# Relative-position attention: turned maxima behind a step's scores and value products, corner products over the full array, programs without loops

## The chip, the cores and the metric

One core of one Trainium2 chip runs the whole program. The metric is device microseconds of that core, from the start of the execution to its end; times are medians of several executions. A profiled execution gives the trace: every instruction of the engines TensorE (PE, with its weight loads as PEld), VectorE (DVE), ScalarE (ACT), GpSimd (POOL) and SyncE (SP) with start and duration, and the DMA transfers.

## The reference

The input is x, 2 x 2048 x 256 in fp32. The first half is self-attention with relative positions, 16 heads of 16, positions clipped at 20; the second half a mixture of experts. Only the attention is touched by the change.

```python
x = L0_attn_hidden_states                       # (2, 2048, 256)
idx = jnp.clip(pos[None, :] - pos[:, None], -MAX_REL, MAX_REL) + MAX_REL     # MAX_REL = 20
rk2, rv2 = rel_k[idx], rel_v[idx]
attn1 = jnp.einsum('bhqd,bhkd->bhqk', q, k)
attn2 = jnp.einsum('bhqd,qkd->bhqk', q, rk2)
attn = jax.nn.softmax((attn1 + attn2) / scale, axis=-1)
w1 = jnp.einsum('bhqk,bhkd->bhqd', attn, v)
w2 = jnp.einsum('bhqk,qkd->bhqd', attn, rv2)
x = _layernorm(x + (w1 + w2).reshape(B, S, E) @ Wo.T + bo)
x = _layernorm(x + ffn(x))                      # top-2 of 8 experts by the mean of x, gelu, then a layernorm with gamma, beta
```

## The kernel before

The program has four parts: small tables, projections (q, k and v go to DRAM, q and k split into bf16 parts), `attention`, and `experts`. `attention` works on eight groups, each four heads of one batch entry. In a group the 2048 queries are four query chunks of 512 (`qc`), the 2048 keys are 16 key tiles of 128 (`kt`).

**Two passes over the scores.** The first pass, for query tiles in rows, finds each row's maximum. Its work is cut into jobs that PE writes to a ring of three PSUM banks (`sc_ps`, `RING = 3`), and DVE empties each bank. A job "m" (`scores`, L810) is one score product of 128 x 512 and DVE reduces it to a maximum (L1034); where keys are near the queries, DVE adds the relative part `near` (L1039). A job "d" (L749) makes rows of relative scores, which ACT copies (L915) and writes to DRAM; SP reads them back skewed into `near` and `side` (`load_near`, L649 to L655). A job "r" (L773) turns the maxima of a chunk: when the last "m" of a chunk is reduced, DVE splits the maxima into three bf16 parts in five chained small operations (`split_rows`, L1077 to L1081), PE turns them, DVE copies them to `mt`, and SP puts them into three further rows of `qs`. Jobs "w" and "t" finish a group's output.

The second pass has a step for each chunk and key tile, 64 in a group. In a step PE makes the transposed scores of two heads (`second(go, n, 0)`), those of the other two (`second(go, n, 1)`), both into the four banks `st_ps` (L828, L830, L837), ACT takes the exponential to `pr` (L937), and PE multiplies the previous step's `pr` with the values (`values`, L856). POOL copies the band near the diagonal out of `pr` (L986), and subtracts the maxima from `near` once a chunk (`take_off`, L975). At the borders of a query tile a corner of 32 x 32 of relative scores lies in the next or the previous key tile: L837 adds it, as a product of the fp32 tile `side` with a piece of the identity in one 32 x 32 part of the array.

**What sets the order.** Each engine's program is written out in order. `plan` deals the first pass's jobs of the next chunk, 4 to 6 of them, to each second-pass step of the present chunk; `chunk` on PE places them around the two `second` and the `values` of the step. PLAN_C1, PLAN_C2, PLAN_A and PLAN_B belong to query chunks 1, 2, 3 and the next group's 0. In PLAN_A and PLAN_C2 the job "r" comes right behind the chunk's last "m", in the others two "m" later. All five engines run a loop over seven turns whose body is these four chunks; the last group's chunks 1 to 3 stand behind the loop, written out. Semaphore values inside the loop come from a register (L598).

Of the kernel before, what the change touches and what calls it, by code (L numbers as in the profile page):

```python
# [5 lines left out]
F32 = mybir.dt.float32  # L6
BF16 = mybir.dt.bfloat16
# [431 lines left out]
def attention(nc, t):  # L439
# [7 lines left out]
    with ExitStack() as ctx:  # L447
# [6 lines left out]
        side = sb("side", [P, 2, HG * TPC, HP], F32)  # L454
# [26 lines left out]
        s_side = [sem(f"side_loaded{i}") for i in range(2)]  # L481
# [121 lines left out]
        def _(sp):  # L603
# [34 lines left out]
            def load_near(go, qc, last):  # L638
# [6 lines left out]
                for k in range(2):  # L645
# [54 lines left out]
            def store(go):  # L700

                sp.wait_ge(s_taken, val(go, NJ, NJ + (AT_B + JB.index(JWT[-1]) + 1 if go[1] == 0 else AT_A + len(JWT))))
# [13 lines left out]
            with sp.Fori(0, B * NG - 1) as g:  # L716
                rows((g, 0), 1)
                load_near((g, 0), 2, ((g, 0), 1))
                load_q((g, 1), 0, 1, s_q)
                rows((g, 0), 2)  # L720
                load_near((g, 0), 3, ((g, 0), 2))
                load_ahead((g, 1), (g, 0))
                rows((g, 0), 3)
                load_first((g, 1), (g, 0))
                rows((g, 1), 0)
                load_near((g, 1), 1, ((g, 0), 4))
                load_rest((g, 1), (g, 0))
                store((g, 0))
# [10 lines left out]
        def _(pe):  # L739
# [13 lines left out]
            def run_job(go, job, at):  # L753
# [6 lines left out]
                if kind == "d":  # L760
# [3 lines left out]
                    if job == r0[0] and not isinstance(go[0], int):  # L764
                        loaded, ahead = s_q, (go[0], go[1] + 1)
# [48 lines left out]
            def second(go, n, pair):  # L814
# [46 lines left out]

            def chunk(go, qc, steps):

                for i, mine in enumerate(steps):
                    n = QT * qc + i
                    prev = lambda: values(*((go, n - 1) if n else ((go[0], go[1] - 1), STEPS - 1)))
                    if n == 0 and isinstance(go[0], int):
# [21 lines left out]
            pe.wait_ge(s_ones, 7)  # L889
            chunk((0, 0), 0, PLAN_B0)  # L890
            with pe.Fori(0, B * NG - 1) as g:
                chunk((g, 0), 1, PLAN_C1)
                chunk((g, 0), 2, PLAN_C2)
                chunk((g, 0), 3, PLAN_A)
                chunk((g, 1), 0, PLAN_B)
# [8 lines left out]
        def _(act):  # L904
# [38 lines left out]
            with act.Fori(0, B * NG - 1) as g:  # L943
                chunk((g, 0), 1, PLAN_C1)
                chunk((g, 0), 2, PLAN_C2)
                chunk((g, 0), 3, PLAN_A)
                chunk((g, 1), 0, PLAN_B)
# [751 lines left out]
```

## Time and profile before

| what | value |
|---|---|
| median of 3 runs | 2780.17 us (2777.75 to 2781.43) |
| the profiled execution's own time | 2780.79 us |
| its span, first to last instruction | 2778.7 us |
| mean granted clock of TensorE | 0.954 of full speed |
| PE busy | 2477.2 us, 89% |
| DVE busy | 1797.3 us, 65% |
| ACT busy | 1319.8 us, 47% |
| POOL busy | 486.4 us, 18% |
| attention's steps | from about 250 to 2200 us of the span |

Busy is the time in which an engine executed something; a busy PE is not a PE at its peak, since ends of matmuls are modelled. The start of one matmul to the start of the next is the better measure of what it costs. The span and the execution's own time differ by 2.1 us, which no change of the kernel's order touches.

### The profile page before, as it was taken

The page shows a single profiled execution, that of the slowest core. Times are in us where ns is not written, and L with a number is a line of the kernel's source. Part 1 is how long each engine was busy: PE and PEld are TensorE (multiplying, and loading weights), DVE is VectorE, ACT ScalarE, POOL GpSimd, SP SyncE. Part 2 cuts the span into 40 slices and gives each one's busy share as a digit, 9 for nine tenths or more (in the row PEclk, how much of TensorE's full clock was granted, in tenths as well). Part 3 has the DMA queues.
Part 4 walks back from the last instruction along what each step waited for, and adds up shares of the span by engine and source line. Part 5 has one row for each costly group of instructions (what it writes and reads, how often), then busy time and mean ns, then how long its engine had stood idle before and what let it go on. Part 6 is the DMA issues. An engine that isn't in the chain of part 4 may idle for free. (4 is left out here: it accounts for less than half of the span.)

```text
span 2778.7 us, 55011 instructions
## 1 busy us (share of the span) xinstructions
PE 2477.2 (89%) x17240; PEld 1152.2 (41%) x17240; DVE 1797.3 (65%) x4873; ACT 1319.8 (47%) x1541; POOL 486.4 (18%) x892
## 2 busy tenths in 40 slices
PE   4838999999999999999999999899999669989998
PEld 2412333433433343343334334333433346656666
DVE  3848887877777777777877777887786142432123
ACT  2512655455456545555654555565456422342222
POOL 1550211111122112111211121112122120001000
PEclk8966999999999999999999999999999879999999
DMA  4883223333422342442233234333321240001000
GB/s 159 273 235 88 59 63 79 79 79 85 85 64 66 77 81 52 99 91 68 65 81 78 53 69 106 78 69 76 82 51 44 50 132 16 8 23 61 8 8 16
DMA packets 391606, 212.23 MB, mean 76 GB/s; under 512 B 179319, under 2 KB 380539, under 8 KB 391291
## 3 DMA queue, kind: packets, MB, share of 16 engines
q1 hardware_dynamic: 299930, 167.31, 25.4%
q10 hardware_dynamic: 91360, 41.05, 5.6%
q8 instruction: 157, 2.57, 0.4%
q14 instruction: 159, 1.29, 0.2%
HBM read 124.83 MB, written 83.02 MB: 75 GB/s over the span
## 5 line engine op out<-in xcount | busy, mean ns | idle before, releaser
L1034 DVE TENSOR_REDUCE mx<-sc_ps 128x1 f32<-128x512 f32 (+5 forms) x2368 | 1260.1, 570 | 397.1 <-PE sc_ps L810 380.9
L937 ACT ACTIVATE pr<-st_ps 128x1024 f32<-128x1024 f32 x1024 | 1003.7, 1022 | 801.8 <-PE st_ps L830 453.6
L810 PE MATMUL sc_ps<-ks,qs 96*128 96x512 bf16 (+3 forms) x2432 | 718.8, 361 | 58.7 <-DVE on L1069 17.1
L830 PE MATMUL st_ps<-qs,ks 99*128 99x512 bf16 (+3 forms) x2304 | 621.3, 350 | 26.4 <-issue 18.2
L856 PE MATMUL o_ps<-pr,vs 128*32 128x512 f32 (+4 forms) x5120 | 557.5, 525 | 0.4 <-ACT pr L937 0.4
L986 POOL COPY pw<-pr 32x128 f32<-32x128 f32 (+3 forms) x752 | 230.0, 306 | 1259.4 <-ACT pr L937 1163.9
L810 PEld LDWEIGHTS sc_ps<-ks,qs 96*128 96x128 bf16 x2432 | 195.6, 98 | 571.9 <-DVE mx L1034 222.3
L830 PEld LDWEIGHTS st_ps<-qs,ks 99*128 99x128 bf16 x2304 | 215.4, 100 | 222.3 <-ACT pr L937 69.4
L1423 PE MATMUL hp_ps<-x1t,w1s 128*128 128x512 f32 x512 | 231.0, 604 | 21.6 <-ACT hid L1499 17.5
L1499 ACT ACTIVATE hid<-hp_ps,b1s 128x512 f32<-128x512 f32 x128 | 86.1, 686 | 273.9 <-PE hp_ps L1423 273.7
L1437 PE MATMUL op_ps<-w2s,hid 128*128 128x256 f32 x960 | 212.7, 383 | 0.0
L1620 DVE SCALAR_TENSOR_TENSOR y<-op_ps,wb,y 128x256 f32<-128x256 f32 x60 | 24.9, 477 | 280.0 <-PE op_ps L1437 280.0
L1039 DVE CUSTOM_DVE_ANT_0 near<-sc_ps,near 128x160 f32<-128x160 f32 (+1 forms) x704 | 203.9, 290 | 0.0
L1437 PEld LDWEIGHTS op_ps<-w2s,hid 128*128 128x128 f32 x960 | 184.6, 192 | 32.5 <-issue 7.6
L856 PEld LDWEIGHTS o_ps<-pr,vs 128*32 128x32 f32 x5120 | 110.7, 109 | 183.4 <-issue 122.6
L975 POOL TENSOR_TENSOR near<-near,mneg 128x2048 f32<-128x2048 f32 x32 | 115.4, 3607 | 366.1 <-PE sc_ps L810 245.7
L915 ACT ACTIVATE band_rows<-sc_ps 128x332 f32<-128x332 f32 (+1 forms) x215 | 109.7, 510 | 130.4 <-PE sc_ps L749 116.5
L1423 PEld LDWEIGHTS hp_ps<-x1t,w1s 128*128 128x128 f32 x512 | 96.8, 193 | 142.1 <-issue 108.1
L828 PE MATMUL st_ps<-ident,near 128*128 128x128 f32 x512 | 142.7, 279 | 2.6 <-ACT pr L937 1.8
L749 PE MATMUL sc_ps<-line,qs 96*128 96x166 bf16 x528 | 76.2, 243 | 42.8 <-DMA qs<-q_parts 31.4
L837 PEld LDWEIGHTS st_ps<-ident,side 128*32 128x32 f32 x1920 | 71.6, 110 | 95.9 <-issue 95.9
L837 PE MATMUL st_ps<-ident,side 128*32 128x32 f32 x1920 | 110.8, 201 | 0.0
(148 smaller groups left out, 1363.3 us busy)
## 6 DMA issues: line engine op xcount, KB each, us to landing
near<-skewed_rows SPq DMA_DIRECT2D x32, 1280.0 KB, 7.5
skewed_rows<-band_rows ACTq DMA_DIRECT2D x98, 220.5 KB, 2.8
skewed_rows<-band_rows ACTq DMA_DIRECT2D x117, 147.0 KB, 2.1
k_parts<-parts SPq DMA_DIRECT2D x64, 192.0 KB, 3.4
qs<-q_parts SPq DMA_DIRECT2D x192, 64.0 KB, 2.4
ks<-k_parts SPq DMA_DIRECT2D x144, 64.0 KB, 2.3
ks<-k_parts SPq DMA_DIRECT2D x48, 192.0 KB, 6.6
v_ones<-vst SPq DMA_DIRECT2D x64, 136.0 KB, 2.2
```

The source lines that it names most:

```text
L810: mm = pe.matmul(bank[:, a - lo:e - lo], qs[0:KR, qc, h, q0:q0 + P], ks[0:KR, kind, h, a:e], start=(i == 0), stop=True, skip_group_check=True)
L828: mm = pe.transpose(st[:, h, place:place + P], near[:, qc % 2, row + kt, HP:HP + P], ident[:, :])
L830: mm = pe.matmul(st[:, h, a - CH * qc:e - CH * qc], ks[:, kind, h, P * kt:P * kt + P], qs[:, qc, h, a - CH * qc:e - CH * qc], start=(i == ...
L837: mm = pe.matmul(st[rows:rows + HP, h, place:place + HP], side[:, qc % 2, TPC * h + qt - TPC * qc, :], ident[:, pick:pick + HP], start=Fal ...
L856: mm = pe.matmul(ops[HP * h:HP * h + HP, a - CH * qc:e - CH * qc], vs[:, kind, place:place + HP], pr[:, n % PRB, h, a - CH * qc:e - CH * q ...
L937: act.activation(pr[:, n % PRB, 2 * pair:2 * pair + 2, :], st[:, 2 * pair:2 * pair + 2, :], ACT.Exp).then_inc(s_exp, 1)
L975: pool.tensor_tensor(own, own, mneg[:, :].unsqueeze(2).to_broadcast([P, HG * TPC, P]), ALU.add).then_inc(s_less, 1)
L986: pool.tensor_copy(pw[a:e, :, lo:lo + m], pr[a:e, n % PRB, :, lo - CH * qc:lo - CH * qc + m]).then_inc(s_pw, 1)
L1034: ins = dve.tensor_reduce(mx[:, row, place:place + 1], bank[:, a:e], AX.X, ALU.max)
L1039: ins = dve.tensor_tensor_reduce(part, bank[:, a:e], part, 1.0, LOWEST, ALU.add, ALU.max, mx[:, row, place:place + 1])
L1423: mm = pe.matmul(hp[:, f % 2, :], w1s[:, k, kk, P * f:P * f + P], x1t[:, b, kk, CH * c:CH * (c + 1)], start=(kk == 0), stop=(kk == KE - 1))
L1437: mm = pe.matmul(op[:, k, i // 2, E * (i % 2):E * (i % 2) + E], hid[:, m % 2, f, P * i:P * i + P], w2s[:, k, f, :], start=(f == 0), stop=( ...
```

## The change

Three edits, all in `attention`.

1. **The turned maxima.** In a step that holds a job "r", `places_of` puts both `second` and `values` ahead of it: the first `second` behind the chunk's last "m" (or behind the first job), the second one before the last job ahead of "r", `values` right before "r". All other steps keep the places 1, 2 and 4.
2. **The corners.** `side` now holds the corners of both edges, in three copies on partitions 0, 32 and 64 (six DMAs per chunk where there were two), single-buffered. DVE turns them in blocks of 32 x 32 into `corner` (`turn_corners`, ahead of the first "m" with a near part). POOL splits them into three bf16 parts on the three partition blocks of `cparts` (`split_corners`, four operations, behind step 11 of the chunk before). PE multiplies a constant `pick` (96 x 128, zeros with three identities) with 32 columns of `cparts` and adds that to all 128 rows of the scores.
3. **No loops.** `Fori` becomes a Python `for` on all engines; the code is written out seven times and all semaphore values and addresses are constants.

```diff
+        side = sb("side", [HP * PARTS, 2, HG * TPC, HP], F32)
+        corner = sb("corner", [HP * PARTS, 2, HG * TPC, HP], F32)
+        cparts = sb("cparts", [HP * PARTS, 2, 2, HG * TPC, HP], BF16)
+        pick = sb("pick", [HP * PARTS, 2, P], BF16)
...
-                sp.dma_start(side[0:HP, i, :, :],
-                             bass.AP(edge.tensor, edge.offset, [[SIDE, HP], [P * SIDE, HG * TPC], [1, HP]])).then_inc(s_side[i], 16)
-                sp.dma_start(side[P - HP:P, i, :, :],
-                             bass.AP(skew.tensor, o + (P - HP) * PITCH + P, [[PITCH, HP], [SPAN, HG * TPC], [1, HP]])
-                             ).then_inc(s_side[i], 16)
+                if last or qc:
+                    hold(s_corner, val(go, QC, qc))
+                for j in range(PARTS):
+                    sp.dma_start(side[HP * j:HP * j + HP, 0, :, :],
+                                 bass.AP(edge.tensor, edge.offset, [[SIDE, HP], [P * SIDE, HG * TPC], [1, HP]])).then_inc(s_side, 16)
+                    sp.dma_start(side[HP * j:HP * j + HP, 1, :, :],
+                                 bass.AP(skew.tensor, o + (P - HP) * PITCH + P, [[PITCH, HP], [SPAN, HG * TPC], [1, HP]])
+                                 ).then_inc(s_side, 16)
...
-            with sp.Fori(0, B * NG - 1) as g:
-                rows((g, 0), 1)
+            for g in range(B * NG - 1):
+                rows((0, g), 1)
...
-                    pe.wait_ge(s_side[qc % 2], val(go, 16 * QC, 32 * (qc // 2 + 1)))
+                    pe.wait_ge(s_split, val(go, 4 * QC, 4 * (qc + 1)))
...
-                for h in (2 * pair, 2 * pair + 1):
-                    for qt, rows, place, pick in ((kt + 1, P - HP, 0, 0), (kt - 1, 0, P - HP, P - HP)):
-                        if TPC * qc <= qt < TPC * (qc + 1):
-                            place += P * qt - CH * qc
-                            mm = pe.matmul(st[rows:rows + HP, h, place:place + HP], side[:, qc % 2, TPC * h + qt - TPC * qc, :],
-                                           ident[:, pick:pick + HP], start=False, stop=True, skip_group_check=True,
-                                           tile_position=(0, rows))
+                for edge, qt in enumerate((kt + 1, kt - 1)):
+                    if TPC * qc <= qt < TPC * (qc + 1):
+                        place = P * qt - CH * qc + edge * (P - HP)
+                        for h in (2 * pair, 2 * pair + 1):
+                            mm = pe.matmul(st[:, h, place:place + HP], pick[:, edge, :],
+                                           cparts[:, qc % 2, edge, TPC * h + qt - TPC * qc, :],
+                                           start=False, stop=True, skip_group_check=True)
...
+            def places_of(mine):
+
+                kinds = [job[0] for _, _, job in mine]
+                if "r" not in kinds:
+                    return (1, 2, 4)
+                end = kinds.index("r")
+                begin = max([k + 1 for k, (_, _, job) in enumerate(mine) if job in CLOSING and k < end], default=min(1, end))
+                return (begin, max(begin, end - 1), end)
...
-                    places = (0, 0, 0) if i == 0 else (1, 2, 4)
+                    places = (0, 0, 0) if i == 0 else places_of(mine)
...
+            def split_corners(go, qc):
+
+                done = [val(go, 4 * QC, 4 * qc + i + 1) for i in range(4)]
+                parts = cparts[:, qc % 2, :, :, :]
+                pool.wait_ge(s_corner, val(go, QC, qc + 1))
+                pool.sem_inc(s_seen, 1)
+                pool.tensor_copy(parts, corner[:, :, :, :]).then_inc(s_split, 1)
+                pool.wait_ge(s_split, done[0])
+                pool.sem_inc(s_seen, 1)
+                pool.tensor_tensor(corner[0:2 * HP, :, :, :], corner[0:2 * HP, :, :, :], parts[0:2 * HP], ALU.subtract
+                                   ).then_inc(s_split, 1)
...
+                    if i == 11 and following:
+                        split_corners(*following)
...
+            def turn_corners(go, qc):
+
+                dve.wait_ge(s_side, val(go, SIDES * QC, SIDES * (qc + 1)))
+                wait(dve, s_split, val(go, 4 * QC, 4 * qc))
+                dve.transpose(corner[:, :, :, :].rearrange("p e x q -> p (e x q)"),
+                              side[:, :, :, :].rearrange("p e x k -> p (e x k)")).then_inc(s_corner, 1)
...
                     if job == NEXT[qc]:
+                        turn_corners(go, qc)
```

**PE around a job "r".** PE's program of before in a step near the end of query chunk 2 (PLAN_C2). L810 is a product of the first pass, L830 two heads' products of the second, L856 the value products, L773 the turned maxima; REGISTER_ALU computes a semaphore's value.

```order
L810 MATMUL sc_ps<-ks,qs 128x256 x2
L598 REGISTER_ALU
L810 MATMUL sc_ps<-ks,qs 128x384
L810 MATMUL sc_ps<-ks,qs 128x128
L598 REGISTER_ALU
L830 MATMUL st_ps<-qs,ks 128x512 x2
L598 REGISTER_ALU
L771 REGISTER_ALU
L773 MATMUL sc_ps<-identb,mparts 16x128 x3
L598 REGISTER_ALU
L830 MATMUL st_ps<-qs,ks 128x512 x2
```

The same place in the changed kernel, where the lines are L817, L837, L863 and L780.

```order
L817 MATMUL sc_ps<-ks,qs 128x256 x2
L817 MATMUL sc_ps<-ks,qs 128x384
L817 MATMUL sc_ps<-ks,qs 128x128
L837 MATMUL st_ps<-qs,ks 128x512 x4
L863 MATMUL o_ps<-pr,vs 32x512 x4
L780 MATMUL sc_ps<-identb,mparts 16x128 x3
L817 MATMUL sc_ps<-ks,qs 128x512 x4
L837 MATMUL st_ps<-qs,ks 128x512 x2
```

Between the chunk's last "m" (the 384 and 128 columns) and the turn stood two second-pass products; now four and the value products stand there, and four products of the first pass follow the turn in one piece.

**PE at a corner.** The first step of chunk 2 that has corners, before; L837 is the corner product of one head and edge.

```order
L598 REGISTER_ALU
L810 MATMUL sc_ps<-ks,qs 128x512
L598 REGISTER_ALU
L830 MATMUL st_ps<-qs,ks 128x512 x2
L837 MATMUL st_ps<-ident,side 32x32 x2
L598 REGISTER_ALU
L746 REGISTER_ALU
L749 MATMUL sc_ps<-line,qs 128x166 x3
```

And now, where L844 is the corner product, L837 what L830 was and L756 what L749 was.

```order
L817 MATMUL sc_ps<-ks,qs 128x512 x6
L837 MATMUL st_ps<-qs,ks 128x512 x2
L844 MATMUL st_ps<-cparts,pick 128x32 x2
L756 MATMUL sc_ps<-line,qs 128x166 x3
L837 MATMUL st_ps<-qs,ks 128x512 x2
L844 MATMUL st_ps<-cparts,pick 128x32 x2
```

The corner products stay where they were; their number per head and edge in the program is the same, but an fp32 product is executed as two instructions and a bf16 one as one.

## Rows read from the trace of the kernel before

**Rows 1.** First line of the page.

```profile
span 2778.7 us, 55011 instructions
```

**Rows 2.** Stretch of the seven turns: length, busy per engine, granted clock, DMA share, GB/s.

```profile
311.00:2040.00 1729.00, 1615.46 (x13199) 658.27 (x13198) 1322.89 (x3640) 959.03 (x1081) 303.96 (x687) 0.98 0.34 76
```

**Rows 3.** Waits of PE: total us, times, longest.

```profile
PE sc_ps L773 <- DVE mparts L1081: 44.9, 32, 2.4
...
PE st_ps L830 <- issue: 18.2, 7, 3.5
```

**Rows 4.** PE in order of time, where a loop turn ends.

```profile
1049.66 1.07 PE L856 MATMUL o_ps<-pr,vs 128*32 128x512 f32 x8
1053.42 1.54 PE L830 MATMUL st_ps<-qs,ks 99*128 99x512 bf16 x4 [2.69 <-issue]
```

**Rows 5.** DVE in order of time: four closes of a chunk's maxima.

```profile
1041.82 0.25 DVE L1077 TENSOR_REDUCE mneg<-mx 128x16 f32<-128x96 f32 x1
...
1100.70 0.25 DVE L1077 TENSOR_REDUCE mneg<-mx 128x16 f32<-128x96 f32 x1
...
2031.35 0.25 DVE L1077 TENSOR_REDUCE mneg<-mx 128x16 f32<-128x96 f32 x1
...
2085.71 0.25 DVE L1077 TENSOR_REDUCE mneg<-mx 128x16 f32<-128x96 f32 x1
```

**Rows 6.** PE in order of time around a job "r" of chunk 3.

```profile
1216.24 0.38 PE L810 MATMUL sc_ps<-ks,qs 96*128 96x512 bf16 x1
1218.96 0.28 PE L773 MATMUL sc_ps<-identb,mparts 128*16 128x128 bf16 x2 [2.33 <-DVE mparts L1081]
...
1219.07 0.22 PE L773 MATMUL sc_ps<-identb,mparts 128*16 128x128 bf16 x1
```

**Rows 7.** The stretch behind another "r", at 1157.94 us; columns as in rows 2.

```profile
1159.70:1162.90 3.20, 3.20 (x14) 0.87 (x7) 1.94 (x4) 0.33 (x2) 1.97 (x1) 0.50 0.10 30
```

**Rows 8.** PE in order of time in a step with corners.

```profile
1065.80 0.33 PE L830 MATMUL st_ps<-qs,ks 99*128 99x384 bf16 x1
1065.97 0.27 PE L828 MATMUL st_ps<-ident,near 128*128 128x128 f32 x1
1066.08 0.33 PE L830 MATMUL st_ps<-qs,ks 99*128 99x384 bf16 x1
1066.34 0.31 PE L837 MATMUL st_ps<-ident,side 128*32 128x32 f32 x4
1066.58 0.39 PE L810 MATMUL sc_ps<-ks,qs 96*128 96x512 bf16 x1
```

**Rows 9.** Groups of the page: count, busy us, mean ns, idle before.

```profile
L830 PEld LDWEIGHTS st_ps<-qs,ks 99*128 99x128 bf16 x2304 | 215.4, 100 | 222.3 <-ACT pr L937 69.4
...
L837 PE MATMUL st_ps<-ident,side 128*32 128x32 f32 x1920 | 110.8, 201 | 0.0
```

**Rows 10.** Groups of DVE and POOL by shape: count, busy us, mean ns, idle before.

```profile
L1034 DVE TENSOR_REDUCE mx<-sc_ps 128x1 f32<-128x512 f32 x1280 | 821.6, 683 | 327.7 <-PE sc_ps L810 319.3 <-DVEq L1023 4.3
...
L339 POOL TENSOR_TENSOR parts<-rest,parts 128x1024 bf16<-128x1024 f32 x24 | 65.7, 2738 | 80.3 <-DVE parts L368 80.3
...
L1057 DVE STREAM_TRANSPOSE w<-wst 128x512 f32<-128x512 f32 x32 | 22.8, 711 | 4.7 <-PE sc_ps L794 2.1
```

**Rows 11.** SP's issues of `side` in order of time.

```profile
1171.61 4.30 SPq L653 DMA_DIRECT2D side<-side_rows  x1
1175.96 0.49 SPq L655 DMA_DIRECT2D side<-skewed_rows  x1
```

**Rows 12.** DVE in order of time: first near part of that chunk's maxima.

```profile
1189.54 0.18 DVE L1039 CUSTOM_DVE_ANT_0 near<-sc_ps,near 128x32 f32<-128x32 f32 x1
```

**Rows 13.** All 32 issues of L653: duration ns, min, median, max.

```profile
L653 SPq DMA_DIRECT2D side<-side_rows x32: 4252/4686/6475, 213.9 to 2096.8; - x32
```

**Rows 14.** DMA issues of `side`: count, KB each, us to landing.

```profile
side<-skewed_rows SPq DMA_DIRECT2D x32, 64.0 KB, 3.1
```

**Rows 15.** POOL's copy of step 11 of chunk 2, and PE's first products of chunk 3.

```profile
1154.55 0.28 POOL L986 COPY pw<-pr 32x128 f32<-32x128 f32 x1 [4.86 <-ACT pr L937]
...
1169.59 1.27 PE L830 MATMUL st_ps<-qs,ks 99*128 99x512 bf16 x4
```

More of the change, by code:

```diff
@@ L888, in _ @@
                 run_job((0, 0), job, NR0 + i)
-            pe.wait_ge(s_ones, 7)
+            pe.wait_ge(s_ones, 5)
+            pe.wait_ge(s_pick, 1 + 2 * PARTS)
             chunk((0, 0), 0, PLAN_B0)
[L891 to L895, printed above, removed]
+            for g in range(B * NG - 1):
+                chunk((0, g), 1, PLAN_C1)
+                chunk((0, g), 2, PLAN_C2)
+                chunk((0, g), 3, PLAN_A)
+                chunk((0, g + 1), 0, PLAN_B)
             last = (0, B * NG - 1)
@@ L942, in _ @@
             chunk((0, 0), 0, PLAN_B0)
[L943 to L947, printed above, removed]
+            for g in range(B * NG - 1):
+                chunk((0, g), 1, PLAN_C1)
+                chunk((0, g), 2, PLAN_C2)
+                chunk((0, g), 3, PLAN_A)
+                chunk((0, g + 1), 0, PLAN_B)
             for qc, steps in ((1, PLAN_C1), (2, PLAN_C2_END), (3, NONE)):
@@ L963, in _ @@
                     pool.sem_inc(s_seen, 1)
-            for i, first in enumerate((HP, 2 * HP)):
-                pool.memset(side[first:first + HP, :, :, :], 0.0).then_inc(s_ones, 1)
-                pool.wait_ge(s_ones, 6 + i)
-                pool.sem_inc(s_seen, 1)
-            pool.sem_inc(s_pw, 1)
+            pool.memset(pick[:, :, :], 0.0).then_inc(s_pick, 1)
+            pool.wait_ge(s_pick, 1)
+            pool.sem_inc(s_seen, 1)
+            for j in range(PARTS):
+                for edge, place in ((0, P - HP), (1, 0)):
+                    rows = slice(HP * j, HP * j + HP)
+                    pool.tensor_copy(pick[rows, edge, place:place + HP], t["identb"][rows, rows]).then_inc(s_pick, 1)
+                    pool.wait_ge(s_pick, 2 * j + edge + 2)
+                    pool.sem_inc(s_seen, 1)
+            pool.sem_inc(s_pw, 1)
+            def split_corners(go, qc):
+                done = [val(go, 4 * QC, 4 * qc + i + 1) for i in range(4)]
+                parts = cparts[:, qc % 2, :, :, :]
+                pool.wait_ge(s_corner, val(go, QC, qc + 1))
+                pool.sem_inc(s_seen, 1)
+                pool.tensor_copy(parts, corner[:, :, :, :]).then_inc(s_split, 1)
+                pool.wait_ge(s_split, done[0])
+                pool.sem_inc(s_seen, 1)
+                pool.tensor_tensor(corner[0:2 * HP, :, :, :], corner[0:2 * HP, :, :, :], parts[0:2 * HP], ALU.subtract
+                                   ).then_inc(s_split, 1)
+                pool.wait_ge(s_split, done[1])
+                pool.sem_inc(s_seen, 1)
+                pool.tensor_copy(parts[0:2 * HP], corner[0:2 * HP, :, :, :]).then_inc(s_split, 1)
+                pool.wait_ge(s_split, done[2])
+                pool.sem_inc(s_seen, 1)
+                rows = slice(HP, 2 * HP)
+                pool.tensor_tensor(parts[rows], corner[rows, :, :, :], parts[rows], ALU.subtract).then_inc(s_split, 1)
+                pool.wait_ge(s_split, done[3])
+                pool.sem_inc(s_seen, 1)
             def take_off(go, qc):
@@ L989, in band, with chunk @@
                     pool.sem_inc(s_seen, 1)
-            def chunk(go, qc):
+            def chunk(go, qc, following):
                 take_off(go, qc)
@@ L995, in chunk @@
                         band(go, QT * qc + i)
+                    if i == 11 and following:
+                        split_corners(*following)
             pool.memset(pw[:, :, :], 0.0).then_inc(s_pwz, 1)
             pool.wait_ge(s_pwz, 1)
[L999 to L1005 removed]
+            split_corners((0, 0), 0)
+            chunk((0, 0), 0, ((0, 0), 1))
+            for g in range(B * NG - 1):
+                chunk((0, g), 1, ((0, g), 2))
+                chunk((0, g), 2, ((0, g), 3))
+                chunk((0, g), 3, ((0, g + 1), 0))
+                pool.wait_ge(s_job, val((0, g + 1), NJ, AT_B + JB.index(JWT[NW - 1]) + 1))
                 pool.sem_inc(s_seen, 1)
[L1007 removed]
+                chunk((0, g + 1), 0, ((0, g + 1), 1))
+            last = (0, B * NG - 1)
             for qc in range(1, QC):
[L1009 removed]
+                chunk(last, qc, (last, qc + 1) if qc < QC - 1 else None)
         @block.vector
@@ L1103, in _ @@
             outs_at = [(3, 0), (LATE - EARLY + 3, 1)]
-            with dve.Fori(0, B * NG - 1) as g:
-                stream((g, 0), JC[EARLY:], AT_C + EARLY, [(k, (g, 0), qc) for k, qc in outs_at])
-                stream((g, 1), JA, AT_A, [(AHEAD + 3, (g, 0), 2)])
-                stream((g, 1), JB + JC[:EARLY], AT_B, [(K1, (g, 0), 3)])
+            for g in range(B * NG - 1):
+                stream((0, g), JC[EARLY:], AT_C + EARLY, [(k, (0, g), qc) for k, qc in outs_at])
+                stream((0, g + 1), JA, AT_A, [(AHEAD + 3, (0, g), 2)])
+                stream((0, g + 1), JB + JC[:EARLY], AT_B, [(K1, (0, g), 3)])
             last = (0, B * NG - 1)
```

40 lines of the change are left out of this document (16 added, 24 removed).

## The prediction

> **What bounds the kernel now.** The page opens with the span, 2778.7 us [rows 1]. I next read the busy time by stage, for the shares over the whole span mix stages with different limits: in the stretch of the seven turns PE is busy 1615 of 1729 us, DVE 1323, ACT 959, POOL 304 [rows 2]. PE is the engine to shorten; DVE, at 77%, is the next one. DVE's largest group waits for PE's first-pass products, 319 us in all [rows 10]. Then the waits of PE alone: of the few in the attention two belong to this change. Before the turned maxima PE sat idle 44.9 us in 32 waits, and before L830 18.2 us in 7 waits put down to "issue", that is to nothing an engine did [rows 3]. The reader is to see that PE has almost no other idle time, so that most of what PE is spared comes off the time as long as DVE can follow.
>
> **The loops.** At the end of a turn the value products start at 1049.66 us and take about 1.0 us, yet the next L830 starts at 1053.42, after 2.69 us with no releaser [rows 4]. Seven such waits are one per entry of the body. What it costs in full is read from the same jobs twice: from the close of chunk 1's maxima to that of chunk 2's takes 1100.70 - 1041.82 = 58.88 us across a turn's end, and 2085.71 - 2031.35 = 54.36 us in the copy behind the loop [rows 5], 4.5 us less, more than the stall alone. Written out, every turn should be like the copy. Bounds: the stalls alone, 18 us; all seven at 4.5 us, 32 us. I take **28 us**. The register operations in PE's program go too; I give them nothing, since the stall and what follows it explain the difference between the two copies.
>
> **The turned maxima.** In chunk 3 the last "m" starts at 1216.24 and the turn at 1218.96, 2.72 us later, where a product of 512 columns needs 0.22: 2.5 us lost [rows 6]. The chain on DVE (last maximum, five small operations) doesn't change. What changes is what PE has to do meanwhile: two pairs of second-pass products (4 x 0.22) and the value products (1.0), some 1.9 us. In two of a group's four "r" the turn comes right behind the close, and about 0.65 us are left of 2.5; in the other two the idle time, some 0.6 to 0.9 us, vanishes. Counting 0.16 us per wait that the modelled end of a matmul hides, before is 44.9 + 32 x 0.16 = 50 us and after 16 x 0.65 = 10: 40 us saved. Behind such a stall the clock was granted at half, 1.2 instead of 2.4 GHz, from 1159.70 to 1162.90 [rows 7]; PE loses about 1.6 us in it. I reckon with 6 such stretches spared, 10 us. Against it: now four or five first-pass products stand behind a turn in one piece. DVE needs 0.6 to 0.7 us for each [rows 10], PE 0.22, and the ring has three banks: the fourth and fifth wait 0.4 us each beyond the turn's own copy, about 1 us in 16 of the 32 places, 16 us. Net **33 us**; bounds 15 (the bursts cost double) and 50 (they cost nothing).
>
> **The corners.** With the next L810 at 1066.58 and the L830 before the corners at 1066.08, 0.50 us pass, where an L830 of this size is followed after 0.17 [rows 8]: a group of corner products costs 0.33 us, of which the sizes explain little; 0.09 is the delay before the first. The 1920 instructions [rows 9] are 352 such groups (per group of heads 28 of four and 16 of eight instructions; the eight cost hardly more), together 116 us. In their place come 960 bf16 products of 32 columns, each with a weight load of 128 columns. The trace has none such. The nearest rows are the turned maxima's, bf16 with 128 columns moving: one starts 0.055 us behind the other (the first two and the third, 0.11 us later) [rows 6]. Bounds: 32 of 512 columns of 0.22 us, 0.014, if the weight load costs nothing; the busy time of a bf16 weight load of 128 columns, 0.100 [rows 9], if nothing hides it. I take 0.055, as load and stream are then no longer than in that row: 960 x 0.055 = 53 us, 63 saved; by the bounds 103 or 20. In the last third of a chunk's first pass the near parts make DVE as slow as PE, and there PE's gain is lost to waits for a bank. I let 85% pass: **54 us**.
>
> A rule speaks against this edit. The Trainium skill, "TensorE: Matmul & The Clock Gate", section "LDWEIGHTS (loading the stationary operand)", lets a weight load cost its columns divided by 1.2 in ns: 107 for the new 128 columns, 27 for the old 32. By it the corners would cost 960 x 0.107 = 103 us and save 13. The turned maxima's pairs can't decide it, because their weights have only 16 columns.
>
> **The turn on DVE.** A STREAM_TRANSPOSE of 512 columns takes 0.711 us [rows 10]; one of 1024 about 1.4, 32 times: 44 us if all of it ends as wait of PE, nothing if DVE's idle quarter [rows 2] takes it up. It stands just ahead of the dense part, so I take nearly half, **20 us** lost.
>
> **POOL and SP.** `split_corners` is four operations of 1024 columns. The dearest like it took 2.74 us [rows 10]: 11 us at most by that row, 8 more likely. It is queued behind step 11's copy; `take_off` and later copies are queued behind it. The tightest place is chunk 2: copy done at 1154.8, 11 us on is 1165.8, and PE's first products of chunk 3, which wait for the split, start at 1169.6 [rows 15], some 4 us earlier once the stall and the slow clock ahead of them are gone. It just fits; an operation of 3.7 us would cost 4 us a group, about 30 us in all. On SP four more DMAs stand behind `near`, and ahead of loads for later chunks, that have tens of us to spare. They begin at 1171.61 and DVE wants the result at 1189.54 [rows 11, 12], 18 us later. The first issue takes 4.3 us and the second 0.49 [rows 11]: the first waits until the queue has room behind `near`. One long and five short ones end after about 7 us and land 3.1 later [rows 14]. No cost. The copy for setup (POOL's `pick`) lies under the first chunk's maxima.
>
> **Sum.** 28 + 33 + 54 - 20 = 95 us off the profiled execution's 2780.8, which is within 0.7 us of the median: **2686 us**.
>
> **The rivals.**
> - *DVE takes the gain.* The transpose costs its full 44 us, half of the corners' 63 passes, the maxima bring 20: 28 + 20 + 31 - 44 = 35, **2746**. For it: DVE is at 77% and would be at 82% by rows 2 in a stretch 5% shorter, with only three banks between the engines. Against it: in most steps it waits for PE.
> - *The full-width corners are dear.* At 0.100 us a product 20 saved, 17 passed: 28 + 33 + 17 - 20 = 58, **2723**. By the rule of the Trainium skill for a weight load ("TensorE: Matmul & The Clock Gate", the section cited above) it would be this case.
> - *More comes off.* Bursts and transpose hide, corners at 0.03 us: 30 + 45 + 80 - 10 = 145, **2636**.
> - *Slower: the corners arrive late.* Were each of the six issues as long as the first, 4.69 us by the median [rows 13], they would end 28 us after they begin and land about 2 later: 30 against 18 available, 17 with a faster PE. DVE then stands still for 13 us in chunk 0's maxima, once a group, 104 us in all: 2686 + 104 = **2790**. It turns the change slower from about 4.6 us per issue, as 12 us a group use up the 95. Against it is the issue of 0.49 us [rows 11].
>
> **Chances.** Forecast 0.60, DVE 0.16, dear corners 0.11, more 0.08, late corners 0.04, and 0.01 for no effect at all, since the three edits are independent and would all have to fail. A measurement of this kernel can tell 0.2%, 5.6 us, from no change. The forecast's own range is 2655 to 2716 (bounds of the corners and the bursts). To hold 8 in 10 it reaches down to 2645 and up to 2738. Faster 0.94, same 0.02, slower 0.04.
>
> **What would show it.** Right: no wait put down to "issue" before the second-pass products at a group's start; waits before the turned maxima under 15 us in total, idle as PE's list of waits counts it; corner products about 0.055 us apart and no delay of 0.09 ahead of them; 32 transposes of 1.4 us on DVE with no wait for `side`; PE's busy share as high as now in a shorter stretch, DVE's above 80%. Wrong: corner products 0.1 us apart, or PE's waits for a bank of DVE's grown by over 60 us, or DVE waiting for a DMA ahead of the transpose, or PE waiting for POOL at a chunk's first step.

## The result

The changed kernel takes 2751.2 us (median of 4 runs, 2750.45 to 2752.43) against 2779.1 us before (2777.75 to 2781.43): a ratio of 0.990, interval 0.988 to 0.992. That is 28 us faster, where 95 were forecast. The direction was right; the size was far off, and the time lies outside the range on the slow side. The rival "DVE takes the gain" (2746) comes nearest to it in time; what happened was something else, though on the price of one of its terms, the transposes, it was nearer than the forecast.

The profile of the changed kernel begins as before's [rows 1], with 10,000 instructions fewer (corner products in one instruction instead of two, no register operations). First line of its page, then busy time, share and instructions of each engine:

```profile
span 2750.5 us, 45013 instructions
...
PE 2414.1 (88%) x16280; PEld 1131.1 (41%) x16280; DVE 1863.2 (68%) x4905; ACT 1316.1 (48%) x1541; POOL 687.7 (25%) x1025
```

PE was spared 63 us of busy time, but the span fell by 28: PE now stands idle 35 us longer. The list of waits of PE (total us, times, longest) answers to [rows 3]:

```profile
PE sc_ps L780 <- DVE mparts L1136: 53.2, 32, 2.7
PE sc_ps L817 <- DVE mx L1094: 31.1, 68, 6.3
...
PE sc_ps L817 <- DVE mx L1089: 27.6, 116, 0.4
```

The wait put down to "issue" is gone. The wait before the turned maxima, forecast under 15 us, grew from 44.9 to 53.2, although twice as many second-pass products, and the value products too, now stand ahead of it. So what it waits for came later. The instructions of the tile `mparts` (count: ns min/median/max, first and last start) say what:

```profile
L1133 DVE CAST mparts<-mneg x32: 174/404/1141, 247.0 to 2112.6; 128x16 bf16<-128x16 f32 x32
L1134 DVE TENSOR_TENSOR mrest<-mneg,mparts x32: 174/175/177, 247.2 to 2113.8; 128x16 f32<-128x16 f32 x32
L1135 DVE CAST mparts<-mrest x32: 174/950/2054, 247.4 to 2114.0; 128x16 bf16<-128x16 f32 x32
L1136 DVE TENSOR_TENSOR mparts<-mrest,mparts x32: 174/176/177, 247.6 to 2115.0; 128x16 bf16<-128x16 f32 x32
```

Before, every one of the four operations took 0.174 to 0.176 us. Now the two casts of 16 columns, which nobody touched, take up to 1.14 and 2.05 us: 19.1 and 31.9 us in all, 40 more than the 11.2 of before. One close of a chunk, DVE in order of time (start, duration):

```profile
1031.22 0.25 DVE L1132 TENSOR_REDUCE mneg<-mx 128x16 f32<-128x96 f32 x1
1031.51 0.73 DVE L1133 CAST mparts<-mneg 128x16 bf16<-128x16 f32 x1
1032.27 0.17 DVE L1134 TENSOR_TENSOR mrest<-mneg,mparts 128x16 f32<-128x16 f32 x1
1032.48 2.05 DVE L1135 CAST mparts<-mrest 128x16 bf16<-128x16 f32 x1
1034.57 0.18 DVE L1136 TENSOR_TENSOR mparts<-mrest,mparts 128x16 bf16<-128x16 f32 x1
```

And POOL in the same microseconds, which runs `split_corners`:

```profile
1027.67 1.03 POOL L998 CAST cparts<-corner 96x1024 bf16<-96x1024 f32 x1 [0.26 <-POOL pw L1029]
1028.88 2.12 POOL L1001 TENSOR_TENSOR corner<-corner,cparts 64x1024 f32<-64x1024 f32 x1 [0.18 <-POOL cparts L998]
1031.17 1.03 POOL L1005 CAST cparts<-corner 64x1024 bf16<-64x1024 f32 x1 [0.17 <-POOL corner L1001]
1032.38 2.12 POOL L1009 TENSOR_TENSOR cparts<-corner,cparts 32x1024 bf16<-32x1024 f32 x1 [0.18 <-POOL cparts L1005]
```

The reader is to lay the two on each other. DVE's first cast ends at 1032.24, POOL's cast that was running when it came at 1032.20; the second ends at 1034.53, POOL's subtraction at 1034.50. The cast is not slow, it stands still until POOL's operation is through. It is so in the whole attention: 47 of its casts took over 0.25 us, and each of them ended 0.03 to 0.04 us behind the end of one of POOL's four operations. What PE makes of it, in order of time:

```profile
1031.85 1.06 PE L863 MATMUL o_ps<-pr,vs 128*32 128x512 f32 x8
1034.89 0.33 PE L780 MATMUL sc_ps<-identb,mparts 128*16 128x128 bf16 x3 [1.98 <-DVE mparts L1136]
1035.40 2.65 PE L817 MATMUL sc_ps<-ks,qs 96*128 96x512 bf16 x5 [0.18 <-DVE mx L1089]
```

PE waits 1.98 us, and the five products behind it start about 0.5 us apart and no longer 0.22. The stretch that follows, with the columns of [rows 2]:

```profile
1035.30:1042.00 6.70, 6.60 (x19) 1.49 (x19) 5.27 (x10) 2.05 (x2) 3.61 (x1) 0.50 0.02 4
```

The granted clock is 0.50 (1.2 GHz) for 6.7 us, twice as long as behind the stall of [rows 7]. That stall was not shorter, though:

```profile
1157.94 0.33 PE L773 MATMUL sc_ps<-identb,mparts 128*16 128x128 bf16 x3 [2.16 <-DVE mparts L1081]
```

So the length of one stall does not explain the length of the slow stretch; why it doubled stays open. Added from 285 us to the end of PE's value products, the clock stood at half for 99 us, before for 61.

### The profile page after: what moved, and what is told of

Its sections match the earlier page's. It is cut to its first block and busy times, and to the rows that moved or that the text cites. A ratio compares the mean times of both kernels' runs of the same rounds, so it can differ in the third digit from the quotient of the medians.

```text
span 2750.5 us, 45013 instructions
## 1 busy us (share of the span) xinstructions
PE 2414.1 (88%) x16280; PEld 1131.1 (41%) x16280; DVE 1863.2 (68%) x4905; ACT 1316.1 (48%) x1541; POOL 687.7 (25%) x1025
## 5 line engine op out<-in xcount | busy, mean ns | idle before, releaser
L817 PE MATMUL sc_ps<-ks,qs 96*128 96x512 bf16 (+3 forms) x2432 | 733.4, 364 | 105.9 <-DVE mx L1094 31.1
L837 PE MATMUL st_ps<-qs,ks 99*128 99x512 bf16 (+3 forms) x2304 | 623.4, 353 | 9.1 <-DMA qs<-mt 4.5
L863 PE MATMUL o_ps<-pr,vs 128*32 128x512 f32 (+4 forms) x5120 | 558.4, 527 | 0.5 <-ACT pr L954 0.5
L817 PEld LDWEIGHTS sc_ps<-ks,qs 96*128 96x128 bf16 x2432 | 199.3, 98 | 623.1 <-DVE mx L1089 258.0
L837 PEld LDWEIGHTS st_ps<-qs,ks 99*128 99x128 bf16 x2304 | 216.0, 100 | 211.6 <-ACT pr L954 82.4
L863 PEld LDWEIGHTS o_ps<-pr,vs 128*32 128x32 f32 x5120 | 110.0, 109 | 188.0 <-issue 131.5
L756 PE MATMUL sc_ps<-line,qs 96*128 96x166 bf16 x528 | 75.5, 242 | 43.2 <-DMA qs<-q_parts 30.3
L1396 POOL TENSOR_TENSOR xbeta<-x,rows 128x256 f32<-128x256 f32 x32 | 27.2, 890 | 318.5 <-DVE z L1591 318.5
L844 PEld LDWEIGHTS st_ps<-cparts,pick 96*128 96x128 bf16 x960 | 72.8, 97 | 35.8 <-issue 1.3
```

The source lines that it names most:

```text
L817: mm = pe.matmul(bank[:, a - lo:e - lo], qs[0:KR, qc, h, q0:q0 + P], ks[0:KR, kind, h, a:e], start=(i == 0), stop=True, skip_group_check=True)
L837: mm = pe.matmul(st[:, h, a - CH * qc:e - CH * qc], ks[:, kind, h, P * kt:P * kt + P], qs[:, qc, h, a - CH * qc:e - CH * qc], start=(i == ...
L863: mm = pe.matmul(ops[HP * h:HP * h + HP, a - CH * qc:e - CH * qc], vs[:, kind, place:place + HP], pr[:, n % PRB, h, a - CH * qc:e - CH * q ...
```

## The experiments

Theory A: the casts of the chain stand still while POOL's split runs, and with PE's longer waits comes more time at half clock. Theory B: DVE takes the gain, through the transposes and the products that follow a turn in one piece (C: through these bursts alone; D: DVE as a whole is the bound). E, F and G come further down. Each kernel was timed in 5 rounds against the kernel before (2776 to 2777 us in those). "PE wait" is the one before the turned maxima, "half clock" the sum as above. In every kernel a stretch of over 100 us at half clock lies ahead of that sum and one of 24 to 27 us behind it, where the attention's products are done; they are not counted.

| kernel | us | ratio (95%) | PE wait, us | half clock, us |
|---|---|---|---|---|
| before | 2779.1 | | 44.9 | 61 |
| changed | 2751.2 | 0.990 (0.988 to 0.992) | 53.2 | 99 |
| e1 loops only | 2734.4 | 0.984 (0.981 to 0.986) | 45.5 | 41 |
| e2 split two steps earlier | 2678.5 | 0.964 (0.961 to 0.966) | 18.9 | 3 |
| e3 old places | 2798.8 | 1.007 (1.005 to 1.010) | 87.9 | 167 |
| e4 POOL kept busy | 2820.9 | 1.014 (1.011 to 1.017) | 97.0 | 130 |
| e5 loops and places | 2709.1 | 0.975 (0.973 to 0.977) | 16.9 | 0 |
| e6 e2 with old places | 2714.3 | 0.976 (0.974 to 0.979) | 49.5 | 38 |
| e7 e2, turned twice | 2728.4 | 0.982 (0.980 to 0.985) | 19.5 | 51 |
| e8 e2, values behind the turn | 2713.3 | 0.976 (0.974 to 0.978) | 45.5 | 51 |
| e9 e2, transpose ahead of the wait | 2675.3 | 0.963 (0.961 to 0.965) | 18.9 | 0 |
| e10 e9, transpose behind the values | 2675.5 | 0.962 (0.960 to 0.965) | 18.9 | 10 |
| e11 POOL kept busy two steps earlier | 2740.3 | 0.986 (0.984 to 0.989) | 45.9 | 44 |
| e12 casts as reductions | 2736.0 | 0.985 (0.984 to 0.987) | 48.0 | 75 |

**e1: the kernel before, its loops written out.**

```diff
-            with pe.Fori(0, B * NG - 1) as g:
-                chunk((g, 0), 1, PLAN_C1)
+            for g in range(B * NG - 1):
+                chunk((0, g), 1, PLAN_C1)
```

> The kernel before with nothing changed but the loops written out. The forecast gave this 28 us (18 to 32): 2752 us. If that holds, the other two edits together brought nothing (after is at 2751), and something ate what they should bring. If the loops are worth less (a fetch of code that shows up elsewhere once the stall is gone), it is near 2770 and the other edits brought some 20 us.

It took 2734.4: this edit alone is worth 43 us, above the bounds of 18 to 32, and alone is 17 us faster than the whole change. So corners and maxima together cost 17 us where 67 were to be gained.

**e2: the changed kernel, POOL's split behind step 9.**

```diff
-                    if i == 11 and following:
+                    if i == 9 and following:
                         split_corners(*following)
```

> The changed kernel with POOL's split of the corners behind step 9 in place of step 11, so that it ends before the close of a chunk's maxima. Theory A (DVE's two casts in the chain of the maxima stand still while POOL's split runs, 13 + 26 us over the run): the casts fall back to 0.18 us each, PE's waits before the turned maxima fall from 53 to under 20 us, fewer stretches at the half clock, 2700 to 2715 us. Theory B (the first-pass products that now stand in one piece behind a turn wait for DVE, and the transposes fill DVE): the casts may fall back, but the time stays within 8 us of 2751.

One digit moved, and the kernel takes 2678.5 us: 73 less, with the same instructions on every engine, and below the 2700 to 2715 that A expected. The tile `mparts` here:

```profile
L1133 DVE CAST mparts<-mneg x32: 174/174/1118, 248.1 to 2037.8; 128x16 bf16<-128x16 f32 x32
...
L1135 DVE CAST mparts<-mrest x32: 174/174/299, 248.5 to 2038.2; 128x16 bf16<-128x16 f32 x32
```

The medians are back at 0.174. A chunk's close in it, POOL's last operation of the split and then DVE's chain:

```profile
1055.62 2.12 POOL L1009 TENSOR_TENSOR cparts<-corner,cparts 32x1024 bf16<-32x1024 f32 x1 [0.18 <-POOL cparts L1005]
```

```profile
1058.18 0.25 DVE L1132 TENSOR_REDUCE mneg<-mx 128x16 f32<-128x96 f32 x1
1058.47 0.17 DVE L1133 CAST mparts<-mneg 128x16 bf16<-128x16 f32 x1
...
1058.89 0.17 DVE L1135 CAST mparts<-mrest 128x16 bf16<-128x16 f32 x1
```

POOL is through at 1057.74, the close comes at 1058.18; this one has 0.4 us to spare. PE's turn then waits 0.50 us:

```profile
1059.42 0.33 PE L780 MATMUL sc_ps<-identb,mparts 128*16 128x128 bf16 x3 [0.50 <-DVE mparts L1136]
1059.93 0.39 PE L817 MATMUL sc_ps<-ks,qs 96*128 96x512 bf16 x1 [0.19 <-DVE mx L1089]
1060.16 0.60 PE L837 MATMUL st_ps<-qs,ks 99*128 99x512 bf16 x2
```

and the products behind it start 0.22 us apart: the clock did not fall. This bears A out, and speaks against B and D as the cause of what was missing from the changed kernel, since transposes, bursts and the work of DVE are the same in both.

**e3: the changed kernel with the places 1, 2 and 4 in every step.**

```diff
-                    places = (0, 0, 0) if i == 0 else places_of(mine)
+                    places = (0, 0, 0) if i == 0 else (1, 2, 4)
```

> The changed kernel with the places 1, 2 and 4 of before in every step. Theory A: the stretched chain now stands open before the turned maxima, with nothing behind which it can hide: waits there of 45 + 40 = 85 us, and a time of 2765 to 2780 us, slower than after. Theory B: the pieces of four and five products behind a turn are gone, which gives back more than the longer wait costs: 2735 to 2748 us.

2798.8 us, slower than before and than the 2765 to 2780 of A: with the old places nothing covers the longer chain, and the PE wait rises to 87.9 us. Its longest is 4.1 us, and the clock stands at half for 167 us.

**e4: e1 with four operations on POOL behind step 11, of the split's kinds and sizes, whose results nobody uses.** Corners and places are those of before.

```diff
+            def work():
+                junks.link(pool, pool.tensor_copy(junkb[:, :], junk[:, :]))
+                junks.link(pool, pool.tensor_tensor(junk[0:2 * HP, :], junk[0:2 * HP, :], junkb[0:2 * HP, :], ALU.subtract))
...
+                    if i == 11:
+                        work()
```

> The kernel before with the loops written out (as e1) and, behind step 11 of each chunk, four POOL operations of the split's kinds and sizes on tiles that nobody else uses; corners and places as before. Theory A: the casts of the chain stretch by the same 40 us, PE's waits before the turned maxima grow from 45 to some 80 us, and the time is 40 us or more above e1. Theory B: POOL's work is free, the same time as e1 within 5 us.

It is the cause by itself: 87 us on top of e1, for work on which nothing depends. The chain in it:

```profile
L1093 DVE CAST mparts<-mneg x32: 174/489/1228, 244.6 to 2179.2; 128x16 bf16<-128x16 f32 x32
L1094 DVE TENSOR_TENSOR mrest<-mneg,mparts x32: 174/176/1056, 244.8 to 2180.4; 128x16 f32<-128x16 f32 x32
L1095 DVE CAST mparts<-mrest x32: 174/895/1981, 245.0 to 2181.5; 128x16 bf16<-128x16 f32 x32
L1096 DVE TENSOR_TENSOR mparts<-mrest,mparts x32: 174/176/1974, 245.2 to 2181.7; 128x16 bf16<-128x16 f32 x32
```

Here some of the subtractions stand still as well. The effect was larger than A had it in e2, e3 and e4: I had counted the stall and too little of the clock. What the clock costs is best read from PE's busy time, as e4 and e1 have the same 17,240 instructions on PE: 2494.6 us against 2459.2. With the 51.5 us of wait that is 87, as measured. Half of the added time at half clock, (130 - 41) / 2 = 45 us, would be the loss if nothing but PE counted in it; it is too high here.

**e5: e1 with `places_of`.**

```diff
-                    places = (0, 0, 0) if i == 0 else (1, 2, 4)
+                    places = (0, 0, 0) if i == 0 else places_of(mine)
```

> e1 (loops written out, 2734 us) with the turned maxima's new places, the corners as before, so no split on POOL. Theory A (the split's overlap was what failed, the placement itself is sound): PE's waits before the turned maxima fall from 45 to under 15 us and the time by 20 to 35 us, to 2700 to 2714. Rival C (the pieces of four and five products behind a turn cost what the placement saves): the waits fall, the time stays within 8 us of 2734.

2709.1: without the split, the new places bring 25 us, and C fell (the wait of under 15 us was just missed). PE's waits in it:

```profile
PE sc_ps L810 <- DVE mx L1043: 25.0, 101, 0.4
...
PE sc_ps L773 <- DVE mparts L1090: 16.9, 23, 2.4
```

The wait for the maxima fell from 45.5 to 16.9, and the wait for a bank rose from 16.4 in e1 to 25.0. The bursts do cost something, 9 us.

**e6: e2 with the old places.** Both edits, of e2 and of e3.

> e2 (split behind step 9, 2678 us) with the old places. Against e1 it is the corners alone, without the overlap; against e2 the placement alone. Theory A and the forecast's price of the corners (54 gained, 20 lost on DVE): 2700 us, waits before the turned maxima near 45 us. If the corners bring less than that, above 2712; if PE's 0.5 us per corner step pass whole, 2680.

2714.3, above the 2712 from which on the corners bring less than was forecast. Corners and early split bring 20 us on e1 here, and the places 36 on top (to e2). On e5 the corners bring 31. The difference between 20 and 31 is not clear of the intervals, and the spans of the profiled executions give 32 both times; that the order matters is not shown.

**e7: e2, every transpose of the corners made twice,** first into a tile that nobody reads.

```diff
+                dve.transpose(spare[:, :],
+                              side[:, :, :, :].rearrange("p e x k -> p (e x k)"))
                 dve.transpose(corner[:, :, :, :].rearrange("p e x q -> p (e x q)"),
```

> e2 with every corner tile turned twice on DVE, the first time into a tile that nobody reads: 32 more transposes of 1.24 us, 40 us of DVE. The forecast let half of such work end as time of PE: 2678 + 20 = 2698 us. Rival D (DVE is by now the bound): all of it, 2715 to 2720. If DVE has slack where the transpose stands: under 2685.

2728.4, where the forecast's "nearly half" asks for 2698 and D for 2715 to 2720. A second set costs 50 us, more than its own 40 us on DVE. PE's wait for the bank of a near part shows it, 64.5 us here and 29.0 in e2:

```profile
PE sc_ps L818 <- DVE mx L1097: 64.5, 81, 7.0
```

**e8: e2, the value products up to two jobs behind the turn,** which splits the burst and gives up their cover.

```diff
-                return (begin, max(begin, end - 1), end)
+                return (begin, max(begin, end - 1), min(end + 3, len(mine)))
```

> e2 with the value products not right before a turned maxima's job but after two products of the first pass behind it; both second-pass pairs stay ahead of it. Rival C (the piece of four and five products behind a turn waits for DVE, 0.4 us a product): the piece is cut in two, PE's waits for a bank of DVE's fall, and the time goes below 2674. If PE's cover before the turn is what counts, the waits before the turned maxima grow by about 1 us in the two tight places of a group, 16 us, plus stretches at the half clock: 2690 to 2705.

2713.3, 35 us worse, as the PE wait went back up to 45.5 and the half clock from 3 to 51. The cover is worth far more than the burst costs: the end of C.

**e9 and e10: does the transpose cost so much for where it stands?** It stood behind DVE's wait for the job that it precedes, so DVE idled for PE and then turned (theory E). e9 puts it ahead of that wait; e10 moves it one to four jobs up as well, to where PE is in its value products.

```diff
+                if job in NEXT:
+                    turn_corners(go, job[1])
                 dve.wait_ge(s_job, val(go, NJ, at + 1))
...
                     if job == NEXT[qc]:
-                        turn_corners(go, qc)
```

> e2 with DVE's transpose ahead of its wait for PE's product instead of behind it; the product is the same one. e7 says that 40 us more of transposes cost 50 us. Theory E (the transpose costs its whole length because DVE first waits for a product and then lets PE's bank stand): DVE starts it 0.2 to 0.7 us earlier each time, 2660 to 2672 us. Rival D (DVE is the bound there): no change beyond 5 us from 2678.

> As e9, and the transpose moved up by 1 to 4 products, to where PE makes the value products and DVE has nothing. Theory E: half or more of the transposes' 50 us comes back, 2640 to 2655 us, and PE's waits for DVE's near maxima fall from 29 to under 12 us. Rival D: within 5 us of 2678.

2675.3 and 2675.5, 3 us below e2 with intervals that overlap: E fell, and both times lie where D expected them. So does e7 nearly, and a stretch of e2's trace says why, from the start of one transpose to the chunk's close (columns as in [rows 2]):

```profile
986.37:1005.77 19.40, 17.25 (x148) 7.60 (x149) 18.47 (x82) 10.51 (x13) 9.97 (x16) 1.00 0.10 26
```

DVE is busy 18.47 of 19.40 us. Over all 32 such stretches it is busy 95% of the time, and 90% in e1, which has no transpose in them. D is wrong for the kernel as a whole, yet in this part of every chunk DVE has next to no slack, and a transpose ahead of it costs its length. That three banks let DVE work ahead too little for e10 to help is the likely reason there, not a shown one.

**e11: e4's unused operations behind step 9.**

> e4 with its spare POOL work behind step 9 in place of step 11. Theory A (only the meeting of POOL's work with the chain of the maxima costs): the casts stay at 0.17 us, waits before the turned maxima near 45 us, the time of e1, 2734 us. If POOL's work slows DVE or the others in general, it stays above 2760.

2740.3 against 2820.9 behind step 11, and 2734.4 without them. The same POOL work costs 87 us in one place. Two steps earlier, which is some 7 us of time, it costs 6, and the intervals do not tell that from nothing; the PE wait is 45.9, as in e1.

**e12: the changed kernel, the chain's two casts written as maxima over one element.** F: only some operations of DVE stand still beside POOL. G: any that comes in that time does.

```diff
-                link(dve.tensor_copy(mparts[:, 0, :], mneg[:, :]), go, 4 * qc + 2)
+                link(dve.tensor_reduce(mparts[:, 0, :], mneg[:, :].unsqueeze(2), AX.X, ALU.max), go, 4 * qc + 2)
```

> The changed kernel, split behind step 11 as in it, with the chain's two casts done as reductions over one element, which give the same values. Theory F (POOL's split stops only DVE's instructions that want both read ports of the SBUF: a fast cast or two tiles as inputs, not a reduction): the two reductions stay under 0.26 us each in all 32 chains, and what stall is left sits in the two TENSOR_TENSORs behind them; the added 40 us shrink, 2700 to 2740 us. Rival G (any SBUF instruction of DVE waits while POOL's TENSOR_TENSOR runs): the reductions stretch to 1 and 2 us as the casts did, 2751 us.

2736.0, 15 us below the changed kernel, with the split still behind step 11. The chain:

```profile
L1133 DVE TENSOR_REDUCE mparts<-mneg x32: 169/170/172, 247.0 to 2095.0; 128x16 bf16<-128x16 f32 x32
L1134 DVE TENSOR_TENSOR mrest<-mneg,mparts x32: 174/203/943, 247.2 to 2095.2; 128x16 f32<-128x16 f32 x32
L1135 DVE TENSOR_REDUCE mparts<-mrest x32: 169/170/171, 247.4 to 2096.1; 128x16 bf16<-128x16 f32 x32
L1136 DVE TENSOR_TENSOR mparts<-mrest,mparts x32: 174/959/2061, 247.6 to 2096.3; 128x16 bf16<-128x16 f32 x32
```

A reduction of the same 16 columns from the same tile to the same tile never takes over 0.172 us; the subtraction with two operands in SBUF behind it now stands still instead. F holds: casts and two-operand subtractions stop, single-operand reductions do not. The Trainium skill, "SBUF — State Buffer", section "SBUF: two separate sides", says that GpSimd and a VectorE operation in a two-port mode or with two SBUF inputs share a pair of ports, and that whichever starts first holds it for its whole instruction. The rows here agree, the end times 1032.24 behind 1032.20 above all; that the casts ran in such a mode no run here shows.

## Why the prediction was wrong

**The failed step: "It just fits" in "POOL and SP", which gave the split no term in the sum, and "The chain on DVE (last maximum, five small operations) doesn't change" in "The turned maxima".** I asked of the split on POOL only who is queued behind it on its own engine and who waits for its result. Both answers hold: no wait of PE for POOL's split appears at a chunk's first step. I did not ask what another engine does while it runs. In the changed kernel it meets the chain of small operations at three of four closes, because the split behind step 11 and the close of the maxima fall into the same microseconds. e2 prices the step at 2751.2 - 2678.5 = 73 us, and e4 the same mechanism alone at 87. In the profiled executions, 79 us apart, it falls into 53.2 - 18.9 = 34 us of wait and 2414.1 - 2368.3 = 46 us that PE is busy longer over the same 16,280 instructions, as the clock stood at half for 99 us against 3. At four closes in a row, from 1088.25 to 1271.76 us, the chain's last operation started 1.91, 2.65, 0.91 and 3.34 us behind the close; 0.91 is the chain undisturbed.

The trace of before could have told. There POOL's only long operation, `take_off`'s subtraction, met DVE seven times while it finished a group's output. One of them, first POOL and then DVE in order of time:

```profile
993.21 3.61 POOL L975 TENSOR_TENSOR near<-near,mneg 128x2048 f32<-128x2048 f32 x1 [35.59 <-PE sc_ps L810]
```

```profile
994.78 0.71 DVE L1057 STREAM_TRANSPOSE w<-wst 128x512 f32<-128x512 f32 x1 [0.28 <-PE sc_ps L794]
996.06 1.04 DVE L1069 TENSOR_TENSOR on<-on,rcp 128x256 f32<-128x256 f32 x1
```

POOL is through at 996.82. The multiplication of two SBUF tiles at L1069 took 1.04 us, where its median over 32 is 0.425; the transpose took its usual 0.71.

The rest of the sum, by the kernels without that collision, is 43 + 20 + 36 = 99 us (e1, e6, e2) for the forecast's 95. The profiled executions give 45, 32 and 30. This is partly luck, as its terms were off both ways:

- **The loops: 43 for 28.** The bounds ended at 32. From close to close, chunk 2 took 58.7 us as a mean of the seven turns before and 54.7 in e1, 28 in all, about what I had taken from [rows 5]. What I left out is the other three chunks, 1.6 us a turn, 11 more. The wait put down to "issue" accounts for 15 us, and PE's busy time over the same 17,240 instructions for 18 (2477.2 to 2459.2), at most (61 - 41) / 2 = 10 of them clock in the attention; that the vanished register operations are the remainder is argued, not shown.
- **The turned maxima: 25 (36 on the other corners) for 33.** Without the split the idle time fell by 29 for 40, PE's busy time, by the clock, by 12 for 10 (2459.2 to 2447.2, no half clock left), and the bursts took 9 for 16: 32 by its parts, 30 between the profiled executions, right in mechanism. "Waits under 15 us" is nearly met in e2 with 18.9, and missed with 53.2 in the changed kernel.
- **The corners: cheaper than 0.055 us each.** PE in order of time in a step with corners, where four products stand in one row:

```profile
1123.83 0.33 PE L837 MATMUL st_ps<-qs,ks 99*128 99x256 bf16 x2
1123.99 0.26 PE L844 MATMUL st_ps<-cparts,pick 96*128 96x32 bf16 x4
1124.10 0.38 PE L817 MATMUL sc_ps<-ks,qs 96*128 96x512 bf16 x1
```

And their weight loads:

```profile
1123.94 0.21 PEld L844 LDWEIGHTS st_ps<-cparts,pick 96*128 96x128 bf16 x4
```

Four in 0.11 us are 0.028 us each, 960 of them 27 us, so PE is spared 89 us instead of 63; from e1 to e6 its busy time fell by 82. That is nearer to the lower bound, 0.014, than to the upper: a weight load takes 0.097 us, but four take 0.21, so they overlap one another and the products. The delay of 0.09 us ahead of the first is gone too, as forecast. "Dear corners" fell. The rule of the Trainium skill ("TensorE: Matmul & The Clock Gate", section "LDWEIGHTS (loading the stationary operand)"), 107 ns for these columns, is near what one load takes in this row, 97 ns, but as the price of a product it doesn't hold here.
- **The transposes: about 50 for 20.** The duration was right, 1.24 us for 1.4:

```profile
L1069 DVE STREAM_TRANSPOSE corner<-side x32: 1230/1241/1243, 220.9 to 2096.0; 96x1024 f32<-96x1024 f32 x32
```

By e7 all of it ends as wait of PE and a little of clock; DVE's idle quarter takes up none, because it lies elsewhere than in the stretch behind the transpose (e9 and e10 above). "Nearly half" was a choice between the ends with no row behind it. Corners and transposes together brought 20 (old places) to 31 us (new ones) for a forecast of 54 - 20 = 34. The wait for the bank of a near part shows the same, 31.1 us where before it was 5.0; 6.3 of it are one wait at the start of the attention.
- **SP: right.** The issues of `side` (count: ns min/median/max) have one long one, and DVE waited for `side` once, 5.0 us at the start of the attention.

```profile
L660 SPq DMA_DIRECT2D side<-side_rows x96: 308/490/5626, 210.5 to 2076.0; - x96
L662 SPq DMA_DIRECT2D side<-skewed_rows x96: 479/488/1748, 215.9 to 2076.4; - x96
```

"DVE takes the gain" had the price of the transposes nearly right (44 for about 50) and the wrong reason for the rest. Its sum let DVE's busy share be the bound, yet e2, with the same operations on DVE, runs 73 us faster. In the stretch that answers to [rows 2] DVE is indeed above 80%, 1373 of 1689 us, as I listed; PE, which I expected as busy as before, is at 92% for 93:

```profile
311.00:2000.00 1689.00, 1549.52 (x12332) 635.83 (x12325) 1372.75 (x3653) 954.07 (x1077) 475.65 (x796) 0.97 0.37 81
```

## What to carry to other kernels

Work put on POOL isn't free because POOL is idle and nobody waits for it: lay its interval over what DVE does then, and above all over short chains on which PE waits. Keep POOL's long operations away from such a chain (two steps earlier were worth 73 us here), or write the chain in operations that don't stop (15 us here, with two of the five still stopping); the fastest kernels here are e9 and e10, at 2675 us, with e2 within their intervals. Look in the trace that you have for an operation that is now and then longer than its median, and at what ran beside it. And where the engine that bounds the kernel stands still, count the clock behind the stall as well: here it cost PE 46 us beside 34 of wait, and 35 beside 51. A busy share of three quarters says nothing of slack at a given place: ask where the idle quarter lies.

## What the runs showed of the hardware

- A cast or a two-operand subtraction on DVE of 0.17 us took up to 2.05 us while POOL worked on 1024 columns. A reduction over SBUF (0.169 to 0.172 us) never did, nor did a transpose of 512 columns (0.71) under POOL's subtraction of 3.61 us. The transposes of 1024 columns (1.230 to 1.243) met only POOL's copies of 0.28 to 0.40 us, so of them it is not shown.
- bf16 products of 32 columns with a weight load of 128 columns follow each other after 0.028 us.
- On POOL, a cast of 1024 columns takes 1.03 us and a subtraction 2.12, whether on 32 or 64 partitions: the split took 6.8 us where 8 to 11 were reckoned.
- A turn of a loop on all five engines, with the register operations that go with it, cost 6 us here (43 / 7), while PE's idle time shows 2.6 us of it [rows 3].
